# Spreading the context's largest value over partitions: a GpSimd partition operation, or a TensorE transpose with a VectorE maximum

### What does this kernel compute?

```python
def _fp8_quant_dequant(x):
    amax = jnp.max(jnp.abs(x))          # over the whole tensor
    scale = 448.0 / jnp.maximum(amax, 1e-12)
    q = jnp.clip(x * scale, -448.0, 448.0).astype(jnp.float8_e4m3fn)
    return q.astype(jnp.float32) / scale

# x: (4, 256, 256), ctx_2048: (4, 256, 256)
x = x + _L0_attn_ref(_layernorm(x), q_kernel, k_kernel, v_kernel, out_kernel)
y = einsum('bmk,bkn->bmn', _fp8_quant_dequant(_layernorm(x)), _fp8_quant_dequant(ctx_2048))
x = x + y + mask_Bx1xS2_ff0
x = x + _L0_ffn_ref(_layernorm(x), router_w, gate_w, up_w, down_w)
```

### Which lines change?

GpSimd's operation over partitions and the four small operations behind it are taken out. In turn 5 VectorE copies its column of 128 maxima to a 128x128 tile. After the last query projection of step 9 TensorE transposes that tile into a projection bank, as a unit of its own in the order in which the two banks are taken. In turn 8 VectorE takes the largest of each row there and forms the scale in four small operations. The rounding on VectorE and GpSimd moves from turn 6 to turn 8. ScalarE has no part in the new unit, so waits on its count are numbered without it.

```diff
--- before.py
+++ after.py
@@ -12,7 +12,6 @@
 F32R = mybir.dt.float32r
 BF16 = mybir.dt.bfloat16
 U32 = mybir.dt.uint32
-RMAX = bass.bass_isa.ReduceOp.max
 
 CORES = 8
 P = 128
@@ -46,6 +45,8 @@
 DVE_PIECES = 5
 
 
+CTX_AFTER = 9
+
 WARM_START, WARM_NORMED, WARM_KEY, WARM_THIRD, WARM_ROUTER = 3, 2, 1, 6, 3
 OWN = 0
 
@@ -69,6 +70,8 @@
             units += [("V", s // HK, t) for t in range(TPB)]
         elif s % HK == HK - 1 and s + 1 < STEPS:
             units += [("X", (s + 1) // HK, t) for t in range(TPB)]
+        if s == CTX_AFTER:
+            units.append(("A", 0, 0))
     return units
 
 
@@ -96,6 +99,7 @@
 
 
     unit_no = {u: n for n, u in enumerate(projection_units())}
+    act_no = {u: n for n, u in enumerate([u for u in projection_units() if u[0] != "A"])}
 
     PROJ = ["wk", "wq0", "wv", "wq1", "wq2", "wq3"]
     OUTS = ["wo0", "wo1", "wo2", "wo3"]
@@ -147,11 +151,11 @@
         router_lo = sb(top, "router_lo", [P, CC, E], F32R)
         expert_no = sb(top, "expert_no", [P, TOP_K, E], F32)
         row_amax_wide = sb(top, "row_amax_wide", [P, P], F32)
+        ctx_amax_wide = sb(top, "ctx_amax_wide", [P, P], F32)
         stats_own = sb(top, "stats_own", [P, 2, 6], F32)
         mean_var_own = sb(top, "mean_var_own", [P, 2, 2], F32)
         rstd_own = sb(top, "rstd_own", [P, 2], F32)
         minus_half = sb(top, "minus_half", [P, TILES], F32)
-        minus_one = sb(top, "minus_one", [P, 1], F32)
         inv_amax = sb(top, "inv_amax", [P, 2], F32)
         amax_row = sb(top, "amax_row", [P, 1], F32)
         amax_all = sb(top, "amax_all", [P, 2], F32)
@@ -576,6 +580,14 @@
                         nc.tensor.matmul(pt_ps[:, 1, 0:3 * W], probs[:, 1, 0, 0:P], probs[:, 1, 0, :],
                                          start=True, stop=True)
 
+                def ctx_spread():
+
+                    unit = ("A", 0, 0)
+                    u = unit_no[unit]
+                    wait(pe, proj_free, u - 1)
+                    pe.wait_ge(ctx_amax, 1)
+                    nc.tensor.transpose(proj_ps[:, u % 2, 0:P], ctx_amax_wide[:], ident[:]).then_inc(proj_full, 1)
+
                 pe.wait_ge(warm_set, 1)
                 warm_up(WARM_START)
                 pe.wait_ge(ident_loaded, 16)
@@ -622,6 +634,8 @@
                     values(turn - 2, 1)
                     transposes(turn - 1, 2)
                     query(turn + 2, 1)
+                    if turn + 2 == CTX_AFTER:
+                        ctx_spread()
 
 
                 pe.wait_ge(rows_ready, 1)
@@ -930,7 +944,7 @@
                     kind, which, t = unit
                     u = unit_no[unit]
                     bank = proj_ps[:, u % 2, :]
-                    dve.wait_ge(proj_act, u + 1)
+                    dve.wait_ge(proj_act, act_no[unit] + 1)
                     if kind == "X":
                         lower(xnt_lo[:, :, t * P:(t + 1) * P], bank[:, 0:C].rearrange("p (a n) -> p a n", a=CC),
                               xnt_hi[:, :, t * P:(t + 1) * P]).then_inc(proj_free, 1)
@@ -1109,12 +1123,26 @@
 
                 def ctx_largest():
                     dve.wait_ge(ctx_loaded, 16)
-                    nc.vector.tensor_reduce(amax_row[:], ctx_raw[:], AX.XY, ALU.max,
-                                            apply_absolute_value=True).then_inc(ctx_amax, 1)
+                    link(dve, dve_chain, dve_links, nc.vector.tensor_reduce(
+                        amax_row[:], ctx_raw[:], AX.XY, ALU.max, apply_absolute_value=True))
+                    nc.vector.tensor_copy(ctx_amax_wide[:], amax_row[:].to_broadcast([P, P])).then_inc(ctx_amax, 1)
+
+                def ctx_scale_of():
+
+                    u = unit_no[("A", 0, 0)]
+                    dve.wait_ge(proj_full, u + 1)
+                    nc.vector.tensor_reduce(amax_all[:, 1:2], proj_ps[:, u % 2, 0:P], AX.X, ALU.max).then_inc(proj_free, 1)
+                    dve.wait_ge(proj_free, u + 1)
+                    link(dve, dve_chain, dve_links, nc.vector.tensor_scalar(
+                        amax_top[:, 1:2], amax_all[:, 1:2], AMAX_EPS, None, ALU.max))
+                    link(dve, dve_chain, dve_links, nc.vector.reciprocal(inv_amax[:, 1:2], amax_top[:, 1:2]))
+                    link(dve, dve_chain, dve_links, nc.vector.tensor_scalar(
+                        q_scale[:, 1:2], inv_amax[:, 1:2], FP8_MAX, None, ALU.mult))
+                    nc.vector.tensor_scalar(dq_part[:, 1:2], amax_top[:, 1:2], 1.0 / FP8_MAX, None,
+                                            ALU.mult).then_inc(ctx_scale, 1)
 
                 def ctx_round():
 
-                    dve.wait_ge(ctx_scale, 1)
                     raw = ctx_raw[:, OWN, :]
                     link(dve, dve_chain, dve_links, nc.vector.tensor_scalar(
                         raw, raw, q_scale[:, 1:2], FP8_MAX, ALU.mult, ALU.min))
@@ -1126,8 +1154,7 @@
                                             ALU.max, ALU.mult).then_inc(ctx_magic, 1)
 
                 nc.vector.memset(probs[:, 1, 0, :], 1.0).then_inc(warm_set, 1)
-                nc.vector.memset(minus_half[:], -0.5)
-                nc.vector.memset(minus_one[:], -1.0).then_inc(consts_set, 1)
+                nc.vector.memset(minus_half[:], -0.5).then_inc(consts_set, 1)
                 def rotate_key(s):
                     if 0 <= s < STEPS:
                         rotate(("K", s, 0))
@@ -1189,6 +1216,8 @@
                     row_extreme(turn - 9, row_least, ALU.min)
                     if turn >= 1:
                         query(turn + 1, 1)
+                    if turn == CTX_AFTER - 1:
+                        ctx_scale_of()
                     if turn >= 1:
                         maxima(turn, 1)
                     if turn >= 2:
@@ -1232,7 +1261,7 @@
                     if turn == 9:
                         own_second_norm()
                     pt_half(turn - 1, 1)
-                    if turn == 6:
+                    if turn == CTX_AFTER - 1:
                         ctx_round()
 
                 def chain(ins):
@@ -1341,7 +1370,7 @@
                     kind, which, t = unit
                     if which == 0:
                         pool.wait_ge(tables_loaded, 48)
-                    pool.wait_ge(proj_act, unit_no[unit] + 1)
+                    pool.wait_ge(proj_act, act_no[unit] + 1)
                     if kind == "K":
                         nc.gpsimd.tensor_tensor(swap[:, 0, 0:T], swap[:, 0, 0:T], sin_sb[:],
                                                 ALU.mult).then_inc(rope_sin, 1)
@@ -1401,16 +1430,6 @@
 
                 def chain(ins):
                     link(pool, pool_chain, pool_links, ins)
-
-                def ctx_scale_of():
-
-                    pool.wait_ge(ctx_amax, 1)
-                    chain(nc.gpsimd.partition_all_reduce(amax_all[:, 1:2], amax_row[:], P, RMAX))
-                    chain(nc.gpsimd.tensor_scalar(amax_top[:, 1:2], amax_all[:, 1:2], AMAX_EPS, None, ALU.max))
-                    chain(nc.gpsimd.tensor_tensor(inv_amax[:, 1:2], amax_top[:, 1:2], minus_one[:], ALU.pow))
-                    nc.gpsimd.tensor_scalar(q_scale[:, 1:2], inv_amax[:, 1:2], FP8_MAX, None,
-                                            ALU.mult).then_inc(ctx_scale, 1)
-                    nc.gpsimd.tensor_scalar(dq_part[:, 1:2], amax_top[:, 1:2], 1.0 / FP8_MAX, None, ALU.mult)
 
                 def ctx_rounding():
 
@@ -1461,10 +1480,8 @@
                         query_low(turn + 1, 1)
                     if turn == 3:
                         lower_piece("wo1")
-                    if turn == 6:
+                    if turn == CTX_AFTER - 1:
                         ctx_rounding()
-                    if turn == 5:
-                        ctx_scale_of()
                     normalise(turn, 1)
                     query_times_sin(turn + 2, 1)
                     key_times_sin(turn + 3)
@@ -1489,6 +1506,7 @@
                 low_parts(0, GATE, UP)
 
                 pool.wait_ge(amax_ready, 1)
+                pool.wait_ge(ctx_scale, 1)
                 chain(nc.gpsimd.tensor_scalar(dq_part[:, 0:1], amax_top[:, 0:1], 1.0 / FP8_MAX, None, ALU.mult))
                 nc.gpsimd.tensor_tensor(dq_scale[:], dq_part[:, 0:1], dq_part[:, 1:2], ALU.mult).then_inc(dq_ready, 1)
                 low_parts(1, GATE)
```

### What does the profiler show before the change?

The page is one execution under the profiler, slowest core; times in us unless marked ns, Lnnn a source line. Parts: engine busy times, 40 slices in busy tenths (PEclk is TensorE's granted clock), DMA queues, the critical chain, the costliest instruction groups (busy, mean ns, idle before and its releaser), DMA issues.

```text
span 315.1 us, 5622 instructions; the slowest of 8 cores (309.1 to 315.1 us)
## 1 busy us (share of the span) xinstructions
PE 265.8 (84%) x1810; PEld 243.0 (77%) x1810; DVE 248.5 (79%) x648; ACT 213.3 (68%) x552; POOL 190.2 (60%) x160
## 2 busy tenths in 40 slices
PE   5678777999999923999999999999999860696996
PEld 2467676789998912999999999999998660396995
DVE  0669969999999931869999898998986458588883
ACT  1377596999997950568988869898775239032761
POOL 0047677774997507679878574686753017591880
PEclk9598899999999985899999999999999996757999
DMA  6783401000100000052000000000695000040000
GB/s 146 247 249 117 134 1 69 0 1 3 68 2 0 2 0 1 0 189 113 2 1 2 0 3 2 1 0 2 195 319 239 2 0 0 0 152 0 0 2 19
DMA packets 4781, 17.99 MB, mean 57 GB/s; under 512 B 912, under 2 KB 1808, under 8 KB 3600
## 3 DMA queue, kind: packets, MB, share of 16 engines
q1 hardware_dynamic: 4752, 17.63, 16.9%
HBM read 17.50 MB, written 0.13 MB: 56 GB/s over the span
## 4 chain that ended last, share of the span: by engine, by line
PE 63%; DVE 19%; issue 8%; ACT 5%; POOL 3%; DMA 2%; DVEq 0%; POOLq 0%
PE proj_ps L444 15%; PE acc_ps L444 13%; PE o_ps L444 10%; PE score_ps L444 5%; PE pt_ps L510 5%; PE score_ps L497 3%; PE acc L444 3%; PE gate_ps L444 2%; DMA x_res<-x_in 2%; DVE q_rot L965 2%; PE up_ps L444 2%; DVE xn L1060 2%; DVE q_rot L948 1%; PE pt_ps L576 1%; DVE proj_lo L922 1%
## 5 line engine op out<-in xcount | busy, mean ns | idle before, releaser
L760 ACT ACTIVATE probs<-probs,row_max 128x128 f32<-128x128 f32 (+1 forms) x128 | 57.1, 450 | 7.0 <-DVE row_max L984 6.2
L1377 POOL TENSOR_TENSOR probs<-probs,row_inv 128x512 f32<-128x512 f32 (+1 forms) x32 | 47.9, 1499 | 11.2 <-DVE row_inv L1007 11.2
L1350 POOL TENSOR_TENSOR swap<-swap,sin_sb 128x512 f32<-128x512 f32 x32 | 46.3, 1448 | 12.3 <-ACT swap L733 12.2
L444 PE MATMUL proj_ps<-xnt_hi,proj_hi 128*128 128x256 f32 x160 | 49.7, 311 | 4.3 <-DVE q_rot L948 2.3
L444 PE MATMUL proj_ps<-xnt_hi,proj_lo 128*128 128x256 f32 x160 | 47.0, 294 | 0.0
L444 PE MATMUL proj_ps<-xnt_lo,proj_hi 128*128 128x256 f32 x160 | 47.0, 294 | 0.0
L965 DVE TENSOR_TENSOR q_rot<-q_rot,swap 128x512 f32<-128x512 f32 x32 | 36.6, 1143 | 11.6 <-POOL swap L1350 11.6
L510 PE MATMUL pt_ps<-ident,probs 128*128 128x128 f32 x192 | 29.7, 279 | 15.1 <-POOL probs L1377 13.1
L510 PEld LDWEIGHTS pt_ps<-ident,probs 128*128 128x128 f32 x192 | 23.7, 144 | 19.7 <-POOL probs L1377 13.7
L780 ACT ACTIVATE o_hi<-o_ps 128x512 fp32r<-128x512 f32 x32 | 18.8, 588 | 29.0 <-PE o_ps L444 28.8
L444 PEld LDWEIGHTS proj_ps<-xnt_hi,proj_hi 128*128 128x128 f32 x160 | 32.7, 204 | 6.3 <-DVE q_rot L948 2.7
(11 more groups left out here) (183 smaller groups left out, 836.2 us busy)
## 6 DMA issues: line engine op xcount, KB each, us to landing
raw_late<-expert_in SPq DMA_DIRECT2D x5, 1152.0 KB, 15.3
raw_early<-expert_in SPq DMA_DIRECT2D x3, 1152.0 KB, 6.6
stage<-wq_in SPq DMA_DIRECT2D x4, 512.0 KB, 4.8
stage<-wo_in SPq DMA_DIRECT2D x4, 512.0 KB, 3.6
x_res<-x_in SPq DMA_DIRECT2D x4, 256.0 KB, 6.0
ctx_raw<-ctx_in SPq DMA_DIRECT2D x1, 1024.0 KB, 8.9
stage<-wk_in SPq DMA_DIRECT2D x1, 512.0 KB, 7.9
stage<-wv_in SPq DMA_DIRECT2D x1, 512.0 KB, 6.3
```

The lines of the kernel that those rows point to most:

```text
L444: last = nc.tensor.matmul(dst, a, b_, start=start and n == 0, stop=stop and n == 2, skip_group_check=skip)
L760: last = nc.scalar.activation(p, p, ACT.Exp, bias=row_max[:, s % 2, h, blk:blk + 1], scale=-1.0, accum_out=row_sum[:, s % 2, h, blk:blk + 1])
L1350: nc.gpsimd.tensor_tensor(v, v, sin_sb[:].unsqueeze(1).to_broadcast([P, 2, T]), ALU.mult).then_inc(rope_sin, 1)
L1377: nc.gpsimd.tensor_tensor(p, p, inv, ALU.mult).then_inc(prob_norm, 1)
```

### What were the times without the change?

| | |
|---|---|
| device time, median of 3 runs | 315.53 us (314.2 to 315.77) |
| profiled execution, span of the slowest core (core 6) | 315.1 us (the 8 cores: 309.1 to 315.1 us) |
| TensorE busy | 265.8 us, 84% |
| VectorE busy | 248.5 us, 79% |
| ScalarE busy | 213.3 us, 68% |
| GpSimd busy | 190.2 us, 60% |
| mean granted TensorE clock, core by core | 0.921 to 0.945 of full speed |

### What happened to the run time?

New time over old: 0.963, so faster.

The changed kernel takes 304.04 us (median) against 315.53 us: a ratio of 0.963 with a 95% interval of 0.958 to 0.968, faster by 11.5 us. The prediction was 303.0 us, between 300.8 and 306.5.

A forecast was written before the change was run, and what follows sets the result against it. TensorE was taken as the full engine through the attention loop, except at one stall. 315.5 us less 13.9 us (11.7 idle, about 2.2 slow clock) plus 1.4 us charged for VectorE gave 303.0 us, between 300.8 and 306.5.

The forecast's parts named there:

- The main cause: Attention loop: GpSimd's operation over partitions takes 0.38 us but stands 5.56 us before and 6.80 us after; removing it gives 13.9 us.
- The rival: Gaps are code GpSimd must load anyway, so TensorE waits elsewhere; VectorE's 2.7 us added in full, 318.2 us; slower: 0.02.
- The clock term: TensorE after its wait, up to 128 us: clock 0.50, 4.4 us of work doable in 2.2 us; about 2.2 us back.
- The idle term: TensorE's wait for normalised probabilities in the loop: 11.66 us idle, counted as 11.7 us given back.
- No later wait would take it up: The 13.9 us of idle time and slow clock lie all on the path, so the whole gain was counted.
- the charge for what was added and moved: 1.4 us, half of 2.7 us added to VectorE; VectorE near its limit, rounding falls into a full turn.
- The copy: 128x128 copy added to VectorE, priced at 1.8 us by the same work near the end of the loop.

### Why was the prediction right, and where its sizes were off?

**The main cause is the stall that GpSimd's operation over partitions made, and it was named rightly.** The operation runs 0.38 us, but GpSimd stood 5.6 us ahead of it and 6.8 us behind it, and TensorE had to wait for the normalisation that came after. TensorE's wait was 11.7 to 12.4 us on the eight cores. With that one operation left out of the old kernel, and nothing else changed, the time fell to 303.4 us, a ratio of 0.959 (0.953 to 0.965), while the whole change measured 304.0 us and 0.963 (0.958 to 0.968). At the next step of the loop, step 6, that run was 14.5 us ahead.

**What the gaps are.** With two such operations back to back, the second started 0.48 us behind the first, and one gap of 5.75 us stood ahead of the pair and one of 7.36 us behind it. So the gaps are no run time, and two calls in a row pay them once; they come on the way in and on the way out. The Trainium skill, "GPSIMD Engine Reference", section "2.1 Instruction dispatch", states that the first call to freshly loaded code pays a load of about 6 us that no instruction in the profile shows; the gap ahead, 5.5 to 5.9 us on the eight cores of the old kernel, agrees with it. The gap behind was 6.7 to 7.2 us there; that it is a load of code too, on the way back, is not shown.

**The rival fell.** It was that the gaps belong to code which GpSimd would have to load at some point anyway, so that they come up at another operation, which would have given 318.2 us. In the run without the operation, and in the changed kernel, no gap of this kind appears at another place on any core.

**The clock term held.** The prediction priced the half clock behind the wait at 2.2 us. With TensorE given 50 unused products during the old kernel's wait, the granted clock stayed at 1.00, and the 13.5 us from the end of the wait to step 6 became 11.2 us: 2.3 us. The loop ended 1.9 us earlier, with GpSimd 0.3 us later in that run.

**The idle term held.** 11.66 us were predicted from core 6, the shortest of the eight waits; core 0 had 12.10 us. In the changed kernel GpSimd's normalisation ends at 107.8 us and TensorE asks for it at 111.2 us, so nothing of that wait is left.

**"No later wait would take it up" did not hold.** With the operation alone left out, the loop was 14.5 us ahead at step 6 but 12.6 us at its end. Of the 1.9 us that were lost again on core 0, 1.5 lie between step 8's third and step 9's second part, where two VectorE operations ran longer beside GpSimd's; seven of the eight cores lost as much there. The changed kernel lost 0.25 us there on seven of its eight cores and 1.7 on one, which the prediction did not foresee either.

**The term that was mis-sized is the charge for what was added and moved.** It was put at 1.4 us, half of 2.7 us of VectorE work; no row gave the half. On core 0 the loop gained 14.5 us to step 6 by losing the operation, and 11.6 us are left behind the loop, so 2.9 us were given back. The changed kernel shows where:
- 0.7 us at the copy of 128x128 in turn 5: with copy, transpose and scale operations left out the loop was that much earlier at step 6.
- 1.6 us in step 8, where TensorE's transposes of the first and third part lie 7.2 us apart, 5.6 before. Leaving the scale operations out changed nothing there (7.2 us). Leaving out the rounding of the context, which the change moved from turn 6, the recovery behind the stall, to turn 8, brought back 5.6 us. With only GpSimd's two operations of it left out, 6.3 us.
- The rest, about 0.5 us, behind step 8.

The prediction's reason was that VectorE is near its own limit and that the rounding falls into a full turn. The rounding did cost time, but the work was priced on the wrong engine. The five scale operations in VectorE's loop cost 0.2 us at most; GpSimd's two roundings, which the prediction didn't price, cost 1.3 of the rounding's 1.9 us. Nor is a full turn enough of a reason. In the run of the old kernel without the operation the rounding stood in turn 6 with no stall ahead of it, and step 6's transposes lay 5.6 us apart, with no more than 0.2 us lost on the way there. So the loss in step 8 goes with its place in turn 8; whether the rounding in turn 6 has a share in what that run lost later, in step 9, was not tried.

The copy was priced too high, at 1.8 us by the same operation behind the loop; it took 0.80 us in turn 5. The row it was priced from shows an operation that ran beside GpSimd: on core 0 of the old kernel that copy ran from 260.41 to 262.20 us while GpSimd worked from 258.53 to 262.11 us, and it ended 0.09 us behind GpSimd. The copy in turn 5 ended 0.08 us behind a GpSimd operation too (105.32 and 105.24 us), so its time without GpSimd beside it is not known.

The two errors of gain and charge partly cancel, 14.5 - 2.9 = 11.6 us measured against 13.9 - 1.4 = 12.5 us, and the median lies 1.0 us above the predicted 303.0 us. That it lies so near is in part luck: the gain was 0.6 us larger than predicted and the charge twice as large.

### What carries over to other kernels?

An operation whose record is short can stop its engine for far longer, here 12.4 us for 0.38 us. Read the idle time ahead of and behind it. The profile put these gaps down to "issue", the engine's own time; only leaving the operation out showed whose they were. The stall of TensorE cost twice, in the wait and in the slow clock behind it, here 12.1 and 2.3 us. And work that is moved has to be priced at its new place and on each engine that does it: the rounding cost 1.9 us in turn 8, most of it through GpSimd, although VectorE was the engine that looked full.

### What was not expected of the hardware?

In these traces a VectorE operation with two inputs in SBUF and a GpSimd operation beside it hold each other up, and which of the two waits can differ from core to core. In the changed kernel without the spreading and scale operations, two of the eight cores lost 1.45 us more in step 9 than the others. Core 0, which lost it, and then core 1, which didn't, each with both engines at the same place:

```profile
150.35 1.01 DVE L974 TENSOR_TENSOR k_lo<-k_rot,k_hi 128x256 fp32r<-128x256 f32 x1
150.35 0.72 POOL L1369 TENSOR_TENSOR q_lo<-q_rot,q_hi 128x256 fp32r<-128x256 f32 x1
```

```profile
153.34 0.41 DVE L974 TENSOR_TENSOR k_lo<-k_rot,k_hi 128x256 fp32r<-128x256 f32 x1
153.34 0.99 POOL L1369 TENSOR_TENSOR q_lo<-q_rot,q_hi 128x256 fp32r<-128x256 f32 x1
```

Both start together to a hundredth of a microsecond. On core 0 GpSimd takes 0.72 us and VectorE 1.01 instead of 0.41; on core 1 VectorE takes its 0.41 us and GpSimd 0.99 instead of 0.72. On core 0 the next VectorE addition of this kind then takes longer as well (1.81 us instead of 0.69), and the 0.6 us grow to 1.45. The Trainium skill, "SBUF — State Buffer", section "Who interferes with whom", states that a VectorE instruction with two SBUF inputs contends with a GpSimd instruction that reads SBUF, and that issue order, not the shape of the operation, decides who blocks. These rows agree as far as they go, as the same two operations came out either way; which was issued first lies below the 0.01 us of the profile.

The same pair of operations stands at this place in the changed kernel and in the old kernel without the operation over partitions. Of the 24 cores of these three runs, VectorE's took 1.00 to 1.02 us on 11, and there TensorE needed 11.5 to 12.5 us from step 8's third to step 9's second part. On the 13 others it took 0.41 us, and TensorE needed 11.0 us. The 11 are all eight cores of the old kernel without the operation, which goes with the 1.5 us it lost there, two of the run above and core 3 of the changed kernel. That the start order alone makes this loss was read from traces and not tried by an experiment.
